# An MoE block with a linear-recurrence layer on one core: u is copied to the output in DRAM and the tiles' results are scattered onto it with the transfer's addition

## The chip, the cores and the metric

The kernel runs on one NeuronCore of one Trainium2 chip. The metric is the device time of one launch in microseconds, lower is better. Times are medians of three runs; the rows come from one further execution that the hardware profiler recorded.

In the rows PE is TensorE's matrix multiplications and PEld its weight loads, DVE is VectorE, ACT is ScalarE, POOL is GpSimd, and SP is the engine whose queue issues most plain transfers. `L501` is line 501 of the kernel.

## The reference

```python
x = L0_attn_u                              # (16, 512, 256) float32: 8192 tokens of 256 numbers
xn = _layernorm(x, axis=-1)                # (x - mean) / sqrt(var + 1e-5)
x = x + attn(xn) + ffn(xn)

# attn: a linear recurrence of 64 states along the sequence
Bu = einsum('bld,nd->bln', u, B_w)         # u is xn here
h[t] = sigmoid(log_lambda) * h[t-1] + Bu[t]     # written with an FFT in the reference
y = einsum('bln,dn->bld', h, C_w) + D * u

# ffn: 8 experts, each token goes to its best expert if it is among that expert's first `cap`
dispatch = one_hot(argmax(softmax(aff))) * (ranks < cap)
for e in range(8):
    xi = inputs * dispatch[..., e]         # a row of zeros for every other token
    out += gelu(xi @ W1[e] + b1[e]) @ W2[e] + b2[e]
```

## The kernel before

The kernel has two stages, each written engine by engine, with semaphores between the engines. The order within an engine is the order of the code.

**First stage, a loop over the 16 sequences (batches) of 512 tokens.** SP loads u into `xu_(b)`, four pieces (`Q` = 4) of 128 tokens side by side; VectorE takes means and variances (`moments`, `variance`, `rstd_of`); ScalarE writes the normed rows `xn_(b)` (`normal`); PE transposes them (`turn`), multiplies them by the state and router weights `bwk` (`states_in`), VectorE runs the recurrence over the columns (`states`), and PE multiplies the states by C (`states_out`). VectorE's `add_y` adds that product to `xu_(b)`, which from then on holds the base rows: everything that the output has besides the experts' part. SP stores the normed rows to `xn_rows` and the base rows to `base_rows` in DRAM, two batches at a time (`xn_store`, `base_store`).

The base rows of before are u + D * xn + y. u itself isn't read again for this: it is xn * deviation + mean. VectorE computes the deviation `dev` per token (line 1030), POOL forms `dxn` = D + dev for the four pieces (line 411, four instructions a batch) and multiplies it by xn into `xu_(b)` (line 416, four a batch), and the mean comes in through one more state row: PE transposes the means into row 0 of the states' product (line 754, four a batch), its decay is set to zero, and row 0 of `ct` is ones. So there are 65 state rows, and the router's 8 rows stand at row 96.

In the same loop SP loads the sixteen halves of the experts' weights (`raw_in(n)`, 1 MiB each, a ring of four buffers), ScalarE sums their magnitudes (`weight_sum`) and splits off a float16 part (`high_part`), PE spreads the sums (`bound`, line 782), and VectorE makes the scales (`weight_scales`) and the remaining part (`low_part`). The split weights go to the places of rows that have been stored (`home_free` waits for that). SP's queue is one written list of stores and loads, each with its waits ahead of it.

After the loop the router's decisions are turned into a list of slots: 39 tiles (`NT`) of 256 tokens, each of one expert, padded with indices beyond the last row.

**Second stage, a loop over the 39 tiles.** POOL gathers the tile's normed rows (`rows_in`, line 463, two transfers of 128 rows each), PE transposes them (`rows_t`, line 882), multiplies them by W1 (`up`, lines 900 to 902) and by W2 (`down`, lines 929 to 931), ScalarE applies gelu, VectorE splits the hidden values (`h_parts`, line 1376), drains the product (`drained`) and adds the base rows (`result`, lines 1415 and 1422), which POOL has gathered (line 511). POOL then scatters the rows to the output (`out_and_base`, line 501, two transfers a tile). For the last two tiles the base rows are gathered into the buffer of normed rows (`last_base`, line 475), and the results leave from there (lines 501 and 487). A small POOL instruction (`gate`, line 402) stands after each wait. POOL's turn m takes the normed rows of tile m, the scatter of tile m-7 and the base rows of tile m-5, in this order; the turn begins when PE has transposed tile m-2. So there are 32 turns with all six transfers (m from 7 to 38).

Of the kernel before, what the change touches and what calls it, by code (L numbers as in the profile page):

```python
# [11 lines left out]
P = 128  # L12


def moe_ssm_kernel(nc, u, log_lambda, B_w, C_w, D_w, waff, W1, b1, W2, b2, threshold, out, xn_dram, base_dram, num_dram):
# [14 lines left out]
    NB = N + 1  # L30
    AT = 96
    NE = AT + E
# [17 lines left out]
    out_rows = out.rearrange("b s d -> (b s) d")  # L50
    w1_v = W1.rearrange("e (k p) f -> e p k f", p=P)
# [3 lines left out]
    with ExitStack() as ctx:  # L55
# [40 lines left out]
        h_act = part(bwt, NT + 1, 4 * E)  # L96
# [6 lines left out]
        tile_expert = part(bwt, 0, NT).bitcast(I32)  # L103
# [39 lines left out]
        dxn = part(work, 3 * QD, QD)  # L143
# [28 lines left out]
        dev = a_rows[:, 5 * T:6 * T]  # L172
# [16 lines left out]
        st_c = ring[:, o + D:o + D + K * NB].rearrange("p (k n) -> p k n", k=K)  # L189
# [19 lines left out]
        def psum(name, cols):  # L209
# [17 lines left out]
            "p_early", "p_late", "consts", "pe_const", "dve_const", "act_const", "lam_exp",  # L227
            "x_in0", "x_in1", "x_in2", "x_in3", "x_in4", "x_in5", "x_in6", "x_in7", "x_in8",
            "w_in0", "w_in1", "w_in2", "w_in3", "w_late0", "w_late1",
            "ve_ok", "std", "rstd_ok", "dev_ok", "xn_ok", "xt_ok", "xt_out", "bu_ok", "scan_ok", "num_ok", "y_ok", "dx_ok", "base_ok",  # L230
# [37 lines left out]
        def xn_free(eng, i):  # L268

            eng.wait_ge(xn_out[i], 16)  # L270
            eng.wait_ge(s["dx_ok"], 2 * (2 * i + 2))
            eng.wait_ge(s["xt_ok"], K * (2 * i + 2))
# [11 lines left out]
        def _(sp):  # L284
# [25 lines left out]

            for b in range(2):
                sp.dma_start(xu_(b), u_v[:, b, :]).then_inc(s[f"x_in{b}"], 16)
# [39 lines left out]
            raw_in(12)  # L352
            base_store(6)
            raw_in(13)
            raw_in(14)
# [14 lines left out]
        def _(pool):  # L370
# [34 lines left out]
            for b in range(B):  # L405

                pool.wait_ge(s["dev_ok"], b // 2 + 1)
                wait(pool, s["dx_ok"], 2 * b)
                pieces = [slice(q * D, (q + 1) * D) for q in range(Q)]
                for q, x in enumerate(pieces):  # L410
                    last = g.tensor_scalar(dxn[:, x], d_bc[:], dev[:, b * Q + q:b * Q + q + 1], 1.0, ALU.add, ALU.mult)
                last.then_inc(s["dx_ok"], 1)
                pool.wait_ge(s["xn_ok"], b + 1)
                pool.wait_ge(s["dx_ok"], 2 * b + 1)
                for x in pieces:
                    last = g.tensor_tensor(xu_(b)[:, x], xn_(b)[:, x], dxn[:, x], ALU.mult)  # L416
                last.then_inc(s["dx_ok"], 1)
# [63 lines left out]
            def out_and_base(t_out, t_base, ro, rb, gate_no):  # L481
                if isinstance(t_out, int) and t_out == NT - 1:
                    for h in range(2):
# [7 lines left out]
                                             bounds_check=bound, oob_is_err=False).then_inc(sc[ro % 2], 16)  # L491
# [7 lines left out]
                if is_tile(t_out):  # L499
                    for h in range(2):  # L500
# [4 lines left out]
                                             bounds_check=bound, oob_is_err=False).then_inc(sc[ro % 2], 16)  # L505
# [19 lines left out]

            for n in range(8):
# [19 lines left out]
        def _(act):  # L546
# [4 lines left out]
            act.dma_start(st_c[:, :, 1:NB], C_w.rearrange("(k p) n -> p k n", p=P)).then_inc(s["p_early"], 16)  # L551
            act.dma_start(lam[1:NB, 0:1], log_lambda).then_inc(s["p_early"], 16)
# [49 lines left out]
            act.wait_ge(s["consts"], 1)  # L602
            a.activation(lam[0:NB, 1:2], lam[0:NB, 0:1], ACT.Exp, scale=-1.0).then_inc(s["lam_exp"], 1)
# [25 lines left out]
            act.wait_ge(s["dx_ok"], 2 * B)  # L629
# [3 lines left out]
            a.activation(small[:, 62:63], lam_c, ACT.Gelu)  # L633
            weight_sum(EARLY, junk_late)
# [899 lines left out]
```

## Time and profile before

| what | value |
|---|---|
| median of 3 runs | 619.64 us (618.97 to 619.64) |
| profiled execution | 621.26 us, its span 619.5 us |
| granted TensorE clock, mean of the span | 0.963 of full speed |
| busy share of the span | PE 94%, DVE 69%, ACT 70%, POOL 69% |
| data moved | 72.63 MB |

The span is the stretch that the trace covers, from the first to the last instruction; the profiled execution's own time has 1.76 us more around it. Busy shares are means over both stages. PE's busy time counts pipelined multiplications with modelled ends.

### The profile page before, as it was taken

How to read it: one execution, taken by the hardware profiler on the slowest of the kernel's cores; microseconds unless marked ns; L12 is line 12 of the kernel's file. 1: busy time of each engine (PE TensorE's matmuls, PEld its weight loads, DVE VectorE, ACT ScalarE, POOL GpSimd, SP SyncE). 2: the span in 40 equal slices, each digit the busy share in tenths (PEclk: the TensorE clock that was granted, in tenths of full speed). 3: DMA queues.
4: the chain of work that ended last, by engine and by line, in shares of the span. 5: the costliest groups of instructions: out<-in, count | busy, mean ns of one | idle time of the engine just before them, and what ended most of it. 6: DMA issues, size and time to landing. Idle time of an engine off the chain costs nothing.

```text
span 619.5 us, 16611 instructions
## 1 busy us (share of the span) xinstructions
PE 583.8 (94%) x4661; PEld 501.4 (81%) x4662; DVE 426.0 (69%) x843; ACT 432.8 (70%) x783; POOL 425.9 (69%) x621
## 2 busy tenths in 40 slices
PE   2998888999789999999999999999999999999995
PEld 1675666777679998889898998989889898988984
DVE  5789989798978988875365655655555555464654
ACT  4887769856879977785667667576666757667570
POOL 2897885801065525888888878777777877878883
PEclk9997869897989999999999999999999999999998
DMA  8994885737310315412222212122111212211120
GB/s 302 411 402 161 272 271 176 256 128 257 137 52 19 121 35 171 138 55 62 72 75 84 83 54 65 50 76 69 60 56 53 79 39 68 63 55 34 51 65 13
DMA packets 33589, 72.63 MB, mean 117 GB/s; under 512 B 6520, under 2 KB 19089, under 8 KB 33553
## 3 DMA queue, kind: packets, MB, share of 16 engines
q1 hardware_dynamic: 21488, 46.67, 21.2%
q0 software_dynamic: 11232, 25.20, 13.2%
q10 hardware_dynamic: 832, 0.31, 0.2%
q8 instruction: 19, 0.31, 0.2%
q14 instruction: 18, 0.14, 0.1%
HBM read 50.64 MB, written 27.00 MB: 125 GB/s over the span
## 4 chain that ended last, share of the span: by engine, by line
PE 70%; DVE 10%; issue 6%; POOL 5%; DMA 4%; ACT 3%; DVEq 0%; SPq 0%; POOLq 0%; ACTq 0%
PE ps_bu L929 10%; PE ps_bu L930 10%; PE ps_bu L931 10%; PE ps_t L900 5%; PE ps_t L902 5%; PE ps_y L902 5%; PE ps_y L901 5%; PE ps_y L900 5%; PE ps_t L901 5%; DMA xn_rows<-area 3%; PE ps_y L768 3%; PE ps_bu L752 2%; POOL out L501 2%; ACT area L567 1%; PE ps_num L882 1%
## 5 line engine op out<-in xcount | busy, mean ns | idle before, releaser
L1376 DVE SCALAR_TENSOR_TENSOR ring<-ring,h_scale 128x512 f16<-128x512 f32 x156 | 114.0, 750 | 84.2 <-ACT ring L694 79.7
L929 PE MATMUL ps_bu<-area,ring 128*128 x616 | 167.9, 273 | 0.4 <-issue 0.3
L930 PE MATMUL ps_bu<-area,ring 128*128 x616 | 167.9, 273 | 0.0
L931 PE MATMUL ps_bu<-area,ring 128*128 x616 | 167.9, 273 | 0.0
L694 ACT ACTIVATE ring<-ring,bwt 128x512 f16<-128x512 f32 x144 | 103.9, 722 | 27.5 <-ACT ring L686 27.5
L511 POOL DMA_INDIRECT work<-base_rows,idx_b x74 | 90.3, 1220 | 17.1 <-issue 14.9
L686 ACT ACTIVATE ring<-ps_t,b1t,inv_in 128x256 f32<-128x256 f32 x156 | 78.6, 556 | 33.0 <-PE ps_t L902 24.2
L463 POOL DMA_INDIRECT work<-xn_rows,idx_x x70 | 80.5, 1150 | 25.1 <-issue 24.5
L501 POOL DMA_INDIRECT out<-ring,idx_b x74 | 82.6, 1116 | 17.4 <-issue 12.4
L900 PE MATMUL ps_t<-work,area 128*128 128x256 f16 x312 | 85.1, 273 | 1.7 <-ACT work L595 1.7
L901 PE MATMUL ps_y<-work,area 128*128 128x256 f16 x312 | 85.0, 273 | 0.0
L902 PE MATMUL ps_y<-work,area 128*128 128x256 f16 x312 | 85.0, 273 | 0.0
L902 PE MATMUL ps_t<-work,area 128*128 128x256 f16 x312 | 85.0, 273 | 0.0
L900 PE MATMUL ps_y<-work,area 128*128 128x256 f16 x312 | 85.0, 273 | 0.0
L901 PE MATMUL ps_t<-work,area 128*128 128x256 f16 x312 | 85.0, 273 | 0.0
L402 POOL TENSOR_TENSOR small<-ones 128x1 f32<-128x1 f32 x153 | 46.9, 307 | 49.5 <-PE ps_g L882 15.1
L686 ACT ACTIVATE ring<-ps_y,b1t,inv_in 128x256 f32<-128x256 f32 x156 | 78.1, 552 | 0.0
L929 PEld LDWEIGHTS ps_bu<-area,ring 128*128 128x128 f16 x616 | 60.3, 98 | 7.8 <-issue 0.9
L930 PEld LDWEIGHTS ps_bu<-area,ring 128*128 128x128 f16 x616 | 60.3, 98 | 7.3
L931 PEld LDWEIGHTS ps_bu<-area,ring 128*128 128x128 f16 x616 | 60.3, 98 | 6.9
L416 POOL TENSOR_TENSOR area<-area,work 128x256 f32<-128x256 f32 x64 | 55.0, 891 | 3.6 <-ACT area L567 1.8
L1415 DVE SCALAR_TENSOR_TENSOR ring<-ring,work 128x256 f32<-128x256 f32 x74 | 32.5, 481 | 35.0 <-DMA work<-base_rows,idx_b 34.8
(298 smaller groups left out, 1085.9 us busy)
## 6 DMA issues: line engine op xcount, KB each, us to landing
ring<-L_ffn_W SPq DMA_DIRECT2D x14, 1024.0 KB, 6.4
xn_rows<-area SPq DMA_DIRECT2D x8, 1024.0 KB, 8.8
base_rows<-area SPq DMA_DIRECT2D x8, 1024.0 KB, 7.2
area<-L_attn_u SPq DMA_DIRECT2D x7, 1024.0 KB, 19.1
work<-L_ffn_W SPq DMA_DIRECT2D x3, 1024.0 KB, 5.7
area<-L_ffn_W SPq DMA_DIRECT2D x3, 1024.0 KB, 5.2
work<-base_rows,idx_b POOLq DMA_INDIRECT x74
out<-ring,idx_b POOLq DMA_INDIRECT x74
```

Of the source, the lines that this page charges most:

```text
L463: g.indirect_dma_start(out=xg[r % 2][:, h * D:(h + 1) * D], out_offset=None, in_=xn_dram, in_offset=bass.IndirectOffsetOnAxis(ap=idx_all[: ...
L501: g.indirect_dma_start(out=out_rows, out_offset=bass.IndirectOffsetOnAxis(ap=(idx_x if ending(t_out) else idx_b)[:, 2 * ro + h:2 * ro + h ...
L511: g.indirect_dma_start(out=bg[rb % 2][:, h * D:(h + 1) * D], out_offset=None, in_=base_dram, in_offset=bass.IndirectOffsetOnAxis(ap=idx_b[ ...
L686: ins = a.activation(h32[:, c * W:(c + 1) * W], ps_h[qt][:, c % CQ * W:(c % CQ + 1) * W], ACT.Gelu, bias=b1t[:, bass.ds(e * C + c, 1)], sc ...
L694: a.activation(hhi[p][:, cs], h32[:, cs], ACT.Copy, scale=h_act[:, bass.ds(e * 4 + qt, 1)]).then_inc(s["f_hhi"], 1)
L900: t.matmul(dst, wh, xhi[p][:, k, :], start=(k == 0), stop=False)
L901: t.matmul(dst, wh, xlo[p][:, k, :], start=False, stop=False)
L902: last = t.matmul(dst, wl, xhi[p][:, k, :], start=False, stop=(k == K - 1))
L929: t.matmul(dst, hh, wh, start=(c == 0), stop=False)
L930: t.matmul(dst, hh, wl, start=False, stop=False)
L931: last = t.matmul(dst, hl, wh, start=False, stop=(c == C - 1))
L1376: v.scalar_tensor_tensor(out=hlo[p][:, cs], in0=h32[:, cs], scalar=h_scale[:, bass.ds(e, 1)], in1=hhi[p][:, cs], op0=ALU.mult, op1=ALU.sub ...
```

## The change

Base rows become D * xn + y. The deviation, `dxn`, the means' transposes and the extra state row go, so there are 64 state rows with the router's right behind them. POOL multiplies xn by D directly. u is copied from DRAM to DRAM into the output by eight transfers of 1 MiB on SP's queue, placed between the weight loads 7 and 14 and the stores among them; POOL waits for all eight before its first scatter. Every scatter of the second stage carries the addition, so the result's rows are added to u where it lies. `h_act` and `tile_expert`, which shared the memory of the state weights, get their own.

```diff
-    NB = N + 1
-    AT = 96
-    NE = AT + E
+    NE = N + E
...
+    out_wide = out.rearrange("b (r m) d -> (b r) (m d)", m=4)
+    u_wide = u.rearrange("b (r m) d -> (b r) (m d)", m=4)
...
+            def u_to_out(i):
+                rows = slice(i * 2 * P, (i + 1) * 2 * P)
+                sp.dma_start(out_wide[rows, :], u_wide[rows, :]).then_inc(s["u_out"], 16)
...
             raw_in(7)
+            u_to_out(0)
             xn_store(4)
             raw_in(8)
+            u_to_out(1)
             base_store(3)
             raw_in(9)
+            u_to_out(2)
             xn_store(5)
             raw_in(10)
+            u_to_out(3)
             base_store(4)
             xn_store(6)
             raw_in(11)
+            u_to_out(4)
             base_store(5)
             xn_store(7)
             raw_in(12)
+            u_to_out(5)
             base_store(6)
+            u_to_out(6)
             raw_in(13)
+            u_to_out(7)
             raw_in(14)
             base_store(7)
             raw_in(15)
...
-            link(g.memset(lam[0:1, 0:1], 0.0))
-            link(g.memset(bwt[:, :], 0.0))
-            link(g.memset(st_c[:, :, 0:1], 1.0))
...
-                pool.wait_ge(s["dev_ok"], b // 2 + 1)
-                wait(pool, s["dx_ok"], 2 * b)
-                pieces = [slice(q * D, (q + 1) * D) for q in range(Q)]
-                for q, x in enumerate(pieces):
-                    last = g.tensor_scalar(dxn[:, x], d_bc[:], dev[:, b * Q + q:b * Q + q + 1], 1.0, ALU.add, ALU.mult)
-                last.then_inc(s["dx_ok"], 1)
                 pool.wait_ge(s["xn_ok"], b + 1)
-                pool.wait_ge(s["dx_ok"], 2 * b + 1)
-                for x in pieces:
-                    last = g.tensor_tensor(xu_(b)[:, x], xn_(b)[:, x], dxn[:, x], ALU.mult)
+                for q in range(Q):
+                    x = slice(q * D, (q + 1) * D)
+                    last = g.tensor_tensor(xu_(b)[:, x], xn_(b)[:, x], d_bc[:], ALU.mult)
                 last.then_inc(s["dx_ok"], 1)
...
-                                             bounds_check=bound, oob_is_err=False).then_inc(sc[ro % 2], 16)
+                                             bounds_check=bound, oob_is_err=False,
+                                             compute_op=ALU.add).then_inc(sc[ro % 2], 16)
...
+            pool.wait_ge(s["u_out"], 8 * 16)
...
-            act.wait_ge(s["dx_ok"], 2 * B)
             a.copy(a_rows, ps_t[:, 0:S]).then_inc(s["rows_ok"], 1)
...
+            act.wait_ge(s["dx_ok"], B)
             weight_sum(EARLY, junk_late)
...
                 for k in range(K):
-                    t.matmul(ps_bu[b % 2][0:NE, :], bwk[:, k, :], xnt[b % 2][:, k, :], start=(k == 0), stop=(k == K - 1))
-                for q in range(Q):
-                    last = t.transpose(every_q(ps_bu[b % 2][0:1, :], q), mv[:, 2 * (b * Q + q):2 * (b * Q + q) + 1], ident[:])
+                    last = t.matmul(ps_bu[b % 2][0:NE, :], bwk[:, k, :], xnt[b % 2][:, k, :], start=(k == 0), stop=(k == K - 1))
                 last.then_inc(s["bu_ok"], 1)
...
-                v.tensor_tensor(dev[:, c0:c1], r_, v_, ALU.mult).then_inc(s["dev_ok"], 1)
...
-                dve.wait_ge(s["dx_ok"], 2 * b + 2)
+                dve.wait_ge(s["dx_ok"], b + 1)
                 v.tensor_tensor(xu_(b), ps_y[:, :], xu_(b), ALU.add).then_inc(s["base_ok"], 1)
```

## Rows read from the trace of the kernel before

**Rows 1.** Busy time by stretch (us): PE, PEld, DVE, ACT, POOL, clock, DMA share, GB/s.

```profile
46.50:108.50 62.00, 54.78 (x218) 39.43 (x218) 57.10 (x141) 49.22 (x69) 47.04 (x63) 0.81 0.67 220
77.50:170.50 93.00, 83.84 (x374) 64.28 (x374) 83.02 (x179) 71.12 (x129) 38.53 (x59) 0.85 0.59 204
400.00:500.00 100.00, 100.00 (x918) 90.05 (x917) 56.67 (x93) 65.68 (x118) 77.40 (x112) 1.00 0.21 65
```

**Rows 2.** Timeline of POOL in the second stage: start, duration, line, operation, idle before.

```profile
400.47 0.19 POOL L402 TENSOR_TENSOR small<-ones 128x1 f32<-128x1 f32 x1 [0.54 <-PE ps_g L882]
...
407.74 1.44 POOL L511 DMA_INDIRECT work<-base_rows,idx_b  x1 [0.15 <-issue]
409.48 1.45 POOL L511 DMA_INDIRECT work<-base_rows,idx_b  x1 [0.31 <-issue]
411.41 0.19 POOL L402 TENSOR_TENSOR small<-ones 128x1 f32<-128x1 f32 x1 [0.48 <-PE ps_num L882]
...
419.24 1.07 POOL L511 DMA_INDIRECT work<-base_rows,idx_b  x1 [0.15 <-issue]
```

**Rows 3.** Chain that ended last, near the end: first and last of eight scatters.

```profile
568.69 1.03 POOL out L501
...
594.92 1.49 POOL out L501
```

**Rows 4.** Groups of instructions from 30 to 140 us.

```profile
L411 POOL TENSOR_SCALAR work<-d_bc,work 128x256 f32<-128x256 f32 x52 | 27.0, 538 | 15.1 <-DVE work L1030 13.2 <-POOL area L416 1.9
...
L754 PE MATMUL ps_bu<-ident,work 128*1 128x128 f32 x56 | 8.8, 282 | 0.0
...
L1030 DVE TENSOR_TENSOR work<-rstd,work 128x8 f32<-128x8 f32 x6 | 0.9, 157 | 0.0
```

**Rows 5.** The same chain, first stage: first and last of five pieces.

```profile
54.22 0.78 PE ps_bu L754 x4
...
127.31 0.45 PE ps_bu L754 x4
```

**Rows 6.** Waits from 0 to 180 us: total, times, longest.

```profile
POOL work L411 <- DVE work L1030: 13.2, 4, 6.3
...
DVE wmax L1045 <- PE ps_g L782: 5.1, 6, 2.0
```

**Rows 7.** Timeline of VectorE, one row of each stage.

```profile
44.59 0.72 DVE L1026 TENSOR_TENSOR work<-work 128x8 f32<-128x8 f32 x1
...
407.48 0.75 DVE L1376 SCALAR_TENSOR_TENSOR ring<-ring,h_scale 128x512 f16<-128x512 f32 x1 [1.07 <-ACT ring L694]
```

**Rows 8.** DMA traffic from 20 to 40 us.

```profile
DMA packets 2259, 8.23 MB, mean 412 GB/s; under 512 B 255, under 2 KB 255, under 8 KB 2256
```

**Rows 9.** Timeline of SP's queue: base stores 4 and 7, loads 12 and 15.

```profile
105.70 0.36 SPq L309 DMA_DIRECT2D base_rows<-area  x1
...
137.16 0.37 SPq L301 DMA_DIRECT2D ring<-L_ffn_W  x1
...
159.80 0.37 SPq L309 DMA_DIRECT2D base_rows<-area  x1
163.78 0.37 SPq L301 DMA_DIRECT2D area<-L_ffn_W  x1
```

**Rows 10.** Timelines of ScalarE and PE where these transfers are needed.

```profile
120.86 2.00 ACT L589 ACTIVATE area<-ring,scale_w 128x2048 f16<-128x2048 f32 x1
...
176.38 3.62 PE L811 MATMUL ps_bu<-area,gelu_b 128*128 128x256 f32 x16
```

**Rows 11.** DMA issues, 104 to 119 and 136 to 170 us: median to landing.

```profile
base_rows<-area SPq DMA_DIRECT2D x2, 1024.0 KB, 8.1
...
area<-L_ffn_W SPq DMA_DIRECT2D x1, 1024.0 KB, 5.2
```

**Rows 12.** Last scatters: their queue from 608 us, and POOL's timeline.

```profile
q0 software_dynamic: 192, 0.00, 1.1%
...
612.73 0.99 POOL L487 DMA_INDIRECT out<-work,idx_x  x1 [0.16 <-POOL small L402]
```

More of the change, by code:

```diff
@@ L94, in moe_ssm_kernel @@
         h_scale = sb("h_scale", E)
-        h_act = part(bwt, NT + 1, 4 * E)
+        h_act = sb("h_act", 4 * E)
         inv_out = sb("inv_out", E)
@@ L102, in moe_ssm_kernel @@
         end9 = sb("end9", E + 1)
-        tile_expert = part(bwt, 0, NT).bitcast(I32)
+        tile_expert = sb("tile_expert", NT, I32)
         idx_x = sb("idx_x", 8, I32)
@@ L188, in moe_ssm_kernel @@
         st_b = ring[0:N, o:o + D]
-        st_c = ring[:, o + D:o + D + K * NB].rearrange("p (k n) -> p k n", k=K)
+        st_c = ring[:, o + D:o + D + K * N].rearrange("p (k n) -> p k n", k=K)
         st_w = ring[0:E, o + 2 * D:o + 3 * D]
@@ L270, in xn_free @@
             eng.wait_ge(xn_out[i], 16)
-            eng.wait_ge(s["dx_ok"], 2 * (2 * i + 2))
+            eng.wait_ge(s["dx_ok"], 2 * i + 2)
             eng.wait_ge(s["xt_ok"], K * (2 * i + 2))
@@ L504, in out_and_base @@
                                              in_=(xg if ending(t_out) else og)[ro % 2][:, h * D:(h + 1) * D], in_offset=None,
-                                             bounds_check=bound, oob_is_err=False).then_inc(sc[ro % 2], 16)
+                                             bounds_check=bound, oob_is_err=False,
+                                             compute_op=ALU.add).then_inc(sc[ro % 2], 16)
                 if is_tile(t_base) and not ending(t_base):
@@ L742, in _ @@
             for k in range(K):
-                t.transpose(ps_bu1[0:NB, 128 + k * P:128 + (k + 1) * P], st_c[:, k, :], ident[:])
+                t.transpose(ps_bu1[0:N, 128 + k * P:128 + (k + 1) * P], st_c[:, k, :], ident[:])
             for k in range(K):
@@ L759, in routed @@
                 for q in range(Q):
-                    last = t.transpose(ps_num[:, q * P + b * E:q * P + (b + 1) * E], every_q(hs[b % 2][AT:NE, :], q),
-                                       ident[AT:NE, AT:NE])
+                    last = t.transpose(ps_num[:, q * P + b * E:q * P + (b + 1) * E], every_q(hs[b % 2][N:NE, :], q),
+                                       ident[N:NE, N:NE])
                 last.then_inc(s["num_ok"], 1)
@@ L767, in states_out @@
                 for q in range(Q):
-                    last = t.matmul(ps_y[:, q * D:(q + 1) * D], every_q(hs[b % 2][0:NB, :], q), ct[0:NB, :],
+                    last = t.matmul(ps_y[:, q * D:(q + 1) * D], every_q(hs[b % 2][0:N, :], q), ct[0:N, :],
                                     start=True, stop=True)
@@ L1092, in _ @@
             dve.wait_ge(s["pe_const"], 1)
-            dve.wait_ge(s["consts"], 1)
-            v.tensor_copy(bwk[:, :, 1:NB], ps_bu1[:, 0:K * N].rearrange("p (k n) -> p k n", k=K))
-            v.tensor_copy(ct[0:NB, :], ps_bu1[0:NB, 128:128 + D])
-            link(v.tensor_copy(bwk[:, :, AT:NE], ps_bu1[:, 384:384 + K * E].rearrange("p (k n) -> p k n", k=K)))
-            v.tensor_tensor(watsq.rearrange("p (k n) -> p k n", k=K), bwk[:, :, AT:NE], bwk[:, :, AT:NE], ALU.mult).then_inc(s["dve_const"], 1)
-            dve.wait_ge(s["lam_exp"], 1)
-            link(v.tensor_scalar(lam[0:NB, 2:3], lam[0:NB, 1:2], 1.0, None, ALU.add))
-            link(v.reciprocal(lam[0:NB, 3:4], lam[0:NB, 2:3]))
-            link(v.memset(lam[0:1, 3:4], 0.0))
+            v.tensor_copy(bwk[:, :, 0:N], ps_bu1[:, 0:K * N].rearrange("p (k n) -> p k n", k=K))
+            v.tensor_copy(ct[0:N, :], ps_bu1[0:N, 128:128 + D])
+            link(v.tensor_copy(bwk[:, :, N:NE], ps_bu1[:, 384:384 + K * E].rearrange("p (k n) -> p k n", k=K)))
+            v.tensor_tensor(watsq.rearrange("p (k n) -> p k n", k=K), bwk[:, :, N:NE], bwk[:, :, N:NE], ALU.mult).then_inc(s["dve_const"], 1)
+            dve.wait_ge(s["lam_exp"], 1)
+            dve.wait_ge(s["consts"], 1)
+            link(v.tensor_scalar(lam[0:N, 2:3], lam[0:N, 1:2], 1.0, None, ALU.add))
+            link(v.reciprocal(lam[0:N, 3:4], lam[0:N, 2:3]))
             def setup():
```

13 lines of the change are left out of this document (5 added, 8 removed).

## The prediction

> **What bounds the kernel now.** I read the page first: TensorE is busy for 94% of the span (the table above), but that is a mean over two stages, so the next view is the table by stretches [rows 1]. In the main loop of the first stage (46.5 to 108.5 us) VectorE is the fullest engine, 57.1 of 62.0 us; PE has 54.8 at a granted clock of 0.81 (some of the time at 1.2 GHz, the rest at 2.4), POOL 47.0. From 400 to 500 us PE has 100.0 of 100.0 us at clock 1.00 (2.4 GHz) and POOL 77.4, which looks like a quarter of room. The timeline of POOL says otherwise [rows 2]. One turn of its loop (a tile) starts with the gate at 400.47 and ends with the second base gather at 409.48 + 1.45 = 410.93; the next gate starts at 411.41. Six indirect transfers with about 0.3 us ahead of each, the gates and the index copies fill 10.46 of 10.94 us, so POOL's room is about 0.45 us a tile. Last I read the chain of waits at the end [rows 3]: from the scatter at 568.69 to the one at 594.92 it runs on POOL without a break, through eight scatters, and then through the last gather of base rows.
>
> So the kernel has a first stage bound mostly by VectorE, a second bound by PE with POOL 0.45 us behind it, and a tail bound by POOL. The change relieves POOL in the first stage and loads it in the second and the tail.
>
> **First stage, removed.** (a) The four transposes of the mean per batch (line 754): 56 in the main loop with 282 ns each [rows 4], pipelined to 0.44 to 0.78 us per batch; the chain of waits passes through them in five batches, 2.6 us in sum [rows 5]. VectorE is next in line: it waits 5.1 us in all for PE's bounds (line 782), which come after the transposes [rows 6], so an earlier PE is used. But where PE itself waits for the add at line 1041, nothing is won. Bounds 0 and 2.6; I take 2.0. (b) VectorE's product at line 1030: six in the loop with 157 ns [rows 4], 0.9 us on an engine that is 92% busy; bounds 0 and 0.9; I take 0.7. (c) POOL's 64 multiplications (line 411): 52 in the loop with 538 ns [rows 4]. The view of waits has no row in which the add at line 1041 waits for POOL, and POOL waits 13.2 us for line 1030 itself [rows 6]: POOL has room here, so their removal is worth 0. They could be worth something through contention: at 44.59 us a 128x8 operation of VectorE takes 0.72 us [rows 7], where line 1030 takes 0.157 for the same size, and the two behind it are as long, so some 1.5 us are lost; but POOL runs line 416 there (tensor times tensor), which stays. 0, with 1.5 as the other bound. Sum of the stage: -2.7 us, bounds 0 and -5.0. Narrower weights (104 to 72 columns), the dropped memsets and the moved wait of ScalarE: no row shows them on the path, 0.
>
> **First stage, added: eight copies of 1 MiB from DRAM to DRAM** on SP's queue, from just behind weight load 7 (`raw_in(7)`) to just ahead of load 14. None waits for a semaphore, but whatever SP issues next stands behind them. A stretch full of loads and stores moves 412 GB/s [rows 8], which is 2.55 us for 1.05 MB; if reading and writing take turns, 5.1 us. Eight cost 20 to 41 us of the DMA engines, which are 59% busy from 77.5 to 170.5 us [rows 1], so 38 us are free. The tight places: base store 4 is issued at 105.70 [rows 9] behind copy 3 and is needed at 120.86, when ScalarE overwrites its home [rows 10]; it lands after 8.1 us now [rows 11], after 13.2 with a slow copy, 2 us early. Later, weight load 12 is issued at 137.16 and three copies follow with loads 13 and 14 and a store: 4 x 2.55 + 3 x 5.1 = 25.5 us, so the queue is empty at 162.7; base store 7, issued at 159.80 and landed 3.98 us later now, then lands about 3 us late, and weight load 15, which waits for it and leaves at 163.78 [rows 9], arrives at 172 instead of 169.0 (5.2 us on its way [rows 11]). PE wants it at 176.38 [rows 10]. Cost 0; what hides the copies is this room of 4 us, and if a copy took 8 us it would be gone and about 5 us lost.
>
> **Second stage, changed: the 78 scatters add.** The base gathers stay, their rows only hold other values, and the data that a plain scatter moves is small, so the question is how long POOL is held by an adding scatter. No row shows one. Call the extra time d. Lower bound 0: four last scatters move no rows at all (0.00 MB) and still hold POOL for 0.99 us [rows 12], against 1.03 for a full one [rows 3], so the time does not follow the bytes. Upper bound by transfers: each row is now read at its destination as well, three transfers instead of two, and if the whole time followed them d would be half of 1.03, 0.5 us. Farther up, if the addition were set up like a second indirect transfer, d would be that of a gather, 1.07 [rows 2]. That row is far: an addition needs no second list of indices. The near rows leave 0 to 0.5, and I take 0.3, a little above the middle, since the nearest row is the full scatter's own, whose two transfers per row become three.
> The Trainium skill (DMA: Bandwidth & Descriptors, section SWDGE vs HWDGE vs iDMA) speaks against the change: accumulating transfers are GpSimd's alone, and software there computes a read and a write descriptor for each operation. By an estimate from that page d would be near 0.5 and the time near 640; no row of this trace shows it.
>
> What d does: in the loop 2d per tile against 0.45 of room. With 0.3 the excess is 0.15 us in each of the 32 turns with six transfers: 4.8 us, and since POOL then never waits, the delay reaches the tail in full. In the tail, eight scatters stand on the chain up to the last base gather and four behind it [rows 3, 12]: 12 x 0.3 = 3.6 us. What waits behind a late POOL is VectorE at line 1415 (base rows), then its line 1376, then PE's last down product.
>
> **Sum.** Made against the profiled execution, 621.26 us (span 619.50 and 1.76 around it), which is 1.62 above the median of the runs shown: -2.7 + 0 + 4.8 + 3.6 = +5.7, so 627.0 there and 625.3 us against the median of 619.64.
>
> **Rivals.**
> *The scatter holds POOL no longer than before* (d below 0.2, hidden in the 0.45): only the first stage's gain stays, 619.64 - 2.7 = 616.9 us. For it: the empty scatters with the time of full ones. Against it: an addition has a third transfer per row. It decides up to 2d = 0.45 in the loop, with 12d eating the gain; the signs change near d = 0.22. Chance 0.34.
> *The loop absorbs the excess.* A base gather that starts at 407.74 while VectorE runs line 1376 (407.48 to 408.23 [rows 7]) takes 1.44 us; one that starts at 419.24, between two such operations, takes 1.07 [rows 2]. When scatters grow, the starts shift; if both gathers then fell into gaps, 2 x 0.37 us more would be free, 1.19 of room in all, and d = 0.3 would cost only the tail: 619.64 - 2.7 + 3.6 = 620.5 us. The Trainium skill (SBUF — State Buffer, section Who interferes with whom) has this as a rule: VectorE with two inputs in SBUF and GpSimd share a port pair as a lock, and whoever starts second waits; the rows agree, 0.37 us each. Against it: line 1376 recurs every 1.8 us (0.75 and an idle 1.07 [rows 7]), so a shift out of one runs into the next. Chance 0.12.
> *The adding scatter costs half as much again or more.* d = 0.5: 0.55 x 32 + 6.0 - 2.7 = +20.9, 640.5 us; d = 1.07: 1.69 x 32 + 12.8 - 2.7 = +64.2, 684 us. Chance 0.14.
> *The copies are slow* (8 us): +5 in place of 0 with d small, about 622. Chance 0.03.
>
> **How the numbers follow.** The forecast (d between 0.2 and 0.45) has 0.37, hardly more than the first rival: 625.3 us, its own range 619 (12 x 0.2 - 2.7, the loop still hidden) to 637 (0.45 x 32 + 5.4 - 2.7). The range for 8 in 10 goes from 615 (first rival with most of the bound of 5.0) to 641 (the third rival's near end); what is left out is most of the third rival and the far end of the first, under 0.2. A measurement of this kernel tells about 0.2%, 1.2 us, from no change. Faster: 0.33 of the first rival, 0.03 of the others, 0.36. The same: 0.05 of the second, 0.04 of the others, 0.09. Slower: the rest, 0.55.
>
> **What would show it.** Scatters of lines 499 to 503 on POOL with a mean above 1.3 us, gates that follow the base gather without a wait, PE below 100% from 400 to 500 us, and VectorE waiting longer at line 1415 would confirm the middle. The first stage is right if the first row transposes of the second stage (line 882) come 2 to 4 us earlier. I am wrong if the scatters still take 1.0 to 1.1 us, or if ScalarE or PE waits for a weight load behind the copies.

## The result and the profile after

The changed kernel takes 645.78 us (median of four runs, 645.70 to 647.71) against 619.61 us for the kernel before beside it (618.97 to 619.64): a ratio of 1.0422, 95% interval 1.0398 to 1.0446. The profiled execution took 645.84 us, its span is 643.9. Line numbers have moved: the scatters are line 503 (the last two 488), the base gathers 514 (the last four 476), the gates 409, the gathers of normed rows 464, the result on VectorE 1414 and 1421, the h products 1375.

The page first: the shares by engine of the chain that ended last, before and after, and the queue of POOL's transfers after (packets, MB, share of 16 engines).

```profile
PE 70%; DVE 10%; issue 6%; POOL 5%; DMA 4%; ACT 3%; DVEq 0%; SPq 0%; POOLq 0%; ACTq 0%
...
POOL 39%; issue 25%; PE 14%; DVE 11%; DMA 4%; ACT 3%; SPq 3%; POOLq 1%; DVEq 0%; ACTq 0%
...
q0 software_dynamic: 18720, 25.21, 20.6%
```

The end of the kernel is now set by POOL, not only in the tail. The queue had 11232 packets before for the same 25.2 MB, and 234 indirect transfers, 48 each; with 156 gathers still at 48, the 78 adding scatters have 144 each.

Groups of POOL (count, busy us, mean ns; then the idle time ahead of them): the base gathers and the scatters before, then three groups after.

```profile
L511 POOL DMA_INDIRECT work<-base_rows,idx_b x74 | 90.3, 1220 | 17.1 <-issue 14.9
...
L501 POOL DMA_INDIRECT out<-ring,idx_b x74 | 82.6, 1116 | 17.4 <-issue 12.4
...
L503 POOL DMA_INDIRECT out<-ring,idx_b x74 | 128.4, 1735 | 17.4 <-issue 12.5 <-POOL idx_b L500 4.6 <-POOL small L409 0.3
L514 POOL DMA_INDIRECT work<-base_rows,idx_b x74 | 81.6, 1103 | 17.2 <-issue 15.7 <-POOL small L409 1.1
...
L417 POOL TENSOR_TENSOR area<-area,d_bc 128x256 f32<-128x256 f32 x64 | 55.1, 891 | 62.3 <-ACT area L571 50.5 <-DMA thr_bc<-L_ffn_affinity_threshold 11.8
```

Scatters went from a mean of 1116 ns to 1735. The base gathers became shorter, 1220 to 1103. The last line is the first stage: POOL's multiplications by (1 + d) are gone, and POOL now waits 50.5 us for ScalarE's line 571 instead.

Busy time by stretch, with the columns of [rows 1]; the first three lines answer to its lines, and the last two are one stretch after and before.

```profile
46.50:108.50 62.00, 52.65 (x190) 35.92 (x190) 56.54 (x138) 48.98 (x69) 32.82 (x32) 0.80 0.86 290
77.50:170.50 93.00, 80.03 (x340) 58.88 (x341) 81.74 (x166) 68.36 (x122) 24.61 (x34) 0.83 0.80 284
...
400.00:500.00 100.00, 100.00 (x918) 90.04 (x917) 53.39 (x94) 66.11 (x120) 82.58 (x110) 1.00 0.33 62
...
300.00:320.00 20.00, 16.42 (x139) 14.13 (x138) 7.95 (x15) 8.70 (x17) 16.49 (x24) 0.91 0.36 63
...
300.00:320.00 20.00, 20.00 (x185) 18.02 (x184) 11.39 (x20) 12.61 (x24) 16.07 (x25) 1.00 0.23 69
```

In the first stage POOL is freed (47.0 to 32.8 us in the first stretch), the DMA engines are fuller (0.59 to 0.80 in the second), and PE and VectorE do about what they did. From 400 to 500 us PE is still at 100.0. From 280 us on it stands still in two places only: 3.6 us around 310 us, and in the tail. In the stretch around 310 us the granted clock also falls to 0.91; both together leave 139 matmuls in place of 185, 46 at 0.108 us or 5.0 us of PE's work.

The waits say whom the late POOL holds up (total us, times, longest); the first line is that of before.

```profile
DVE ring L1415 <- DMA work<-base_rows,idx_b: 34.8, 19, 7.0
...
DVE ring L1414 <- DMA work<-base_rows,idx_b: 160.1, 33, 8.3
...
PE ps_bu L930 <- DVE ring L1375: 17.2, 2, 13.6
```

VectorE waited 34.8 us for base rows before. It works in order, so its h products (line 1375) stand behind that wait, and PE's down products behind them.

**Where the 24.4 us of span went.** The starts of the gathers of normed rows on POOL mark its turns. Before, early in the loop and late in it (first gather of each turn; the last four lines are the tail):

```profile
271.74 1.12 POOL L463 DMA_INDIRECT work<-xn_rows,idx_x  x1
...
281.06 1.05 POOL L463 DMA_INDIRECT work<-xn_rows,idx_x  x1 [0.45 <-issue]
...
554.20 1.05 POOL L463 DMA_INDIRECT work<-xn_rows,idx_x  x1 [0.40 <-issue]
...
565.12 1.05 POOL L463 DMA_INDIRECT work<-xn_rows,idx_x  x1 [0.40 <-issue]
566.47 1.42 POOL L463 DMA_INDIRECT work<-xn_rows,idx_x  x1 [0.30 <-issue]
...
598.18 1.02 POOL L511 DMA_INDIRECT work<-base_rows,idx_b  x1 [0.31 <-issue]
...
609.49 0.19 POOL L402 TENSOR_TENSOR small<-ones 128x1 f32<-128x1 f32 x1 [4.25 <-DVE work L1396]
...
614.11 0.99 POOL L487 DMA_INDIRECT out<-work,idx_x  x1 [0.16 <-issue]
```

And after, one late turn with its four transfers, and the same points of the tail:

```profile
276.22 1.04 POOL L464 DMA_INDIRECT work<-xn_rows,idx_x  x1 [0.45 <-issue]
...
287.02 1.04 POOL L464 DMA_INDIRECT work<-xn_rows,idx_x  x1 [0.45 <-issue]
...
570.66 1.04 POOL L464 DMA_INDIRECT work<-xn_rows,idx_x  x1 [0.40 <-issue]
...
573.56 1.63 POOL L503 DMA_INDIRECT out<-ring,idx_b  x1 [0.17 <-issue]
575.50 1.61 POOL L503 DMA_INDIRECT out<-ring,idx_b  x1 [0.30 <-issue]
...
580.94 1.04 POOL L464 DMA_INDIRECT work<-xn_rows,idx_x  x1 [0.40 <-issue]
582.29 1.41 POOL L464 DMA_INDIRECT work<-xn_rows,idx_x  x1 [0.30 <-issue]
...
618.45 1.03 POOL L514 DMA_INDIRECT work<-base_rows,idx_b  x1 [0.31 <-issue]
...
629.85 0.19 POOL L409 TENSOR_TENSOR small<-ones 128x1 f32<-128x1 f32 x1 [2.30 <-DVE work L1395]
...
636.26 1.55 POOL L488 DMA_INDIRECT out<-work,idx_x  x1 [0.16 <-issue]
```

The last line answers to [rows 12], the scatters to [rows 3]. Before, a turn at 271.74 takes 9.32 us and one at 554.20 takes 10.92. PE needs 10.92 for a tile: the late turns are at PE's pace, the early ones at POOL's own. POOL was late and caught up. How late: with turns of 10.92 throughout, the 28 turns up to 565.12 would have begun at 259.4, and they began at 271.74, so POOL was 12.4 us behind. The eleven turns from there to 379.8 us, most of them about 9.65, sum to 108.0 us, where PE's pace would have made 120.1: it made up 12.1, some 1.27 in a plain turn, and then ran at PE's pace. After, a turn of 9.65 has two scatters that are 0.59 longer (1.62 against 1.03), 10.83; that leaves 0.1 us a turn to catch up with, and the 28 turns from 276.22 us on have a mean of 10.88. Of the 12.4 us hardly more than 1 is made up.

The account: the loop's first gather is 0.8 us later (191.7 against 190.9); from there to the gather of the last tile it takes 389.2 instead of 374.2 (15.0: 3.7 more before 276 us, 11.3 not made up); from 566.47 to the last base gather 31.7 becomes 36.2 (4.5: eight scatters at 0.59 are 4.7); from there to the gate of the last tile 11.3 and 11.4 (0.1); to the last scatter 4.6 becomes 6.4 (1.8: three scatters); and from the last scatter to the end of the span 5.4 becomes 7.6 (2.2: the last scatter itself, 0.56, and a later landing). Sum 24.4.

### The profile page after: what moved, and what is told of

Its sections match the earlier page's. It is cut to its first block, busy times and chain, and to the rows that moved or that the text cites. A ratio compares the mean times of both kernels' runs of the same rounds, so it can differ in the third digit from the quotient of the medians.

```text
span 643.9 us, 16382 instructions
## 1 busy us (share of the span) xinstructions
PE 585.5 (91%) x4597; PEld 496.0 (77%) x4598; DVE 415.8 (65%) x834; ACT 431.7 (67%) x783; POOL 424.0 (66%) x554
## 4 chain that ended last, share of the span: by engine, by line
POOL 39%; issue 25%; PE 14%; DVE 11%; DMA 4%; ACT 3%; SPq 3%; POOLq 1%; DVEq 0%; ACTq 0%
POOL out L503 15%; POOL work L514 10%; POOL work L464 6%; POOL small L409 5%; PE ps_y L769 3%; DMA xn_rows<-area 3%; SPq L284 2%; DVE area L1041 1%; ACT area L571 1%; POOL idx_b L500 1%; PE ps_g L812 1%; ACT work L584 1%; PE ps_bu L930 1%; DVE area L1064 1%; PE ps_bu L931 1%
## 5 line engine op out<-in xcount | busy, mean ns | idle before, releaser
L930 PE MATMUL ps_bu<-area,ring 128*128 x616 | 169.7, 275 | 17.6 <-DVE ring L1375 17.2
L931 PE MATMUL ps_bu<-area,ring 128*128 x616 | 169.7, 275 | 0.0
L932 PE MATMUL ps_bu<-area,ring 128*128 x616 | 169.7, 275 | 0.0
L503 POOL DMA_INDIRECT out<-ring,idx_b x74 | 128.4, 1735 | 17.4 <-issue 12.5
L1414 DVE SCALAR_TENSOR_TENSOR ring<-ring,work 128x256 f32<-128x256 f32 x74 | 32.7, 484 | 160.1 <-DMA work<-base_rows,idx_b 160.1
L697 ACT ACTIVATE ring<-ring,h_act 128x512 f16<-128x512 f32 x144 | 104.0, 722 | 27.1 <-ACT ring L689 26.0
L1375 DVE SCALAR_TENSOR_TENSOR ring<-ring,h_scale 128x512 f16<-128x512 f32 x156 | 107.9, 748 | 14.7 <-issue 12.9
L417 POOL TENSOR_TENSOR area<-area,d_bc 128x256 f32<-128x256 f32 x64 | 55.1, 891 | 62.3 <-ACT area L571 50.5
L464 POOL DMA_INDIRECT work<-xn_rows,idx_x x70 | 77.0, 1100 | 25.4 <-issue 25.0
L514 POOL DMA_INDIRECT work<-base_rows,idx_b x74 | 81.6, 1103 | 17.2 <-issue 15.7
L409 POOL TENSOR_TENSOR small<-ones 128x1 f32<-128x1 f32 x153 | 58.9, 385 | 41.2 <-PE ps_g L883 12.1
```

Of the source, the lines that this page charges most:

```text
L464: g.indirect_dma_start(out=xg[r % 2][:, h * D:(h + 1) * D], out_offset=None, in_=xn_dram, in_offset=bass.IndirectOffsetOnAxis(ap=idx_all[: ...
L503: g.indirect_dma_start(out=out_rows, out_offset=bass.IndirectOffsetOnAxis(ap=(idx_x if ending(t_out) else idx_b)[:, 2 * ro + h:2 * ro + h ...
L514: g.indirect_dma_start(out=bg[rb % 2][:, h * D:(h + 1) * D], out_offset=None, in_=base_dram, in_offset=bass.IndirectOffsetOnAxis(ap=idx_b[ ...
L697: a.activation(hhi[p][:, cs], h32[:, cs], ACT.Copy, scale=h_act[:, bass.ds(e * 4 + qt, 1)]).then_inc(s["f_hhi"], 1)
L930: t.matmul(dst, hh, wh, start=(c == 0), stop=False)
L931: t.matmul(dst, hh, wl, start=False, stop=False)
```

## Experiments

Two accounts compete. **Theory 1 (the lag):** POOL enters the loop late and can make up 1.27 us a turn as long as its scatters are plain; adding ones use up this room, so the lag it starts with reaches the end, and the scatters of the tail add their 0.59 each. **Theory 2 (the prediction's form):** each turn with adding scatters loses, for good, what exceeds a room of 0.45 us. They say nearly the same of the whole (the prediction's own formula with 0.59 gives 27.7 us) and differ in which tiles lose it. Others: the eight copies, the altered first stage, and the addition's traffic rather than POOL's time. Four kernels each shared a chip with runs of the kernel before; these had medians of 620.6, 619.63 and 620.3 us in the three groups.

### The change without the addition

All of the change, but the scatters are plain; the output lacks u.

```
-    bounds_check=bound, oob_is_err=False,
-    compute_op=ALU.add).then_inc(sc[ro % 2], 16)
+    bounds_check=bound, oob_is_err=False).then_inc(sc[ro % 2], 16)
```

> The changed kernel with the scatters' addition taken out again (copies of u, the leaner first stage and everything else stay; the output then lacks u). If the addition costs POOL the whole loss (theory one): scatters back at 1.0 to 1.1 us, POOL's turns near 9.6 us until it has caught up, time 617 to 620 us. If the copies or the new first stage hold part of the loss (rival): above 622 us.

Measured 619.58 us, ratio 0.9987 (0.9962 to 1.0012): the time of before. The scatters are back at 1121 ns, the early turns at 9.33 to 9.86. So the whole loss is the addition's, and the leaner first stage is worth between -2.4 and +0.7 us.

### The addition without the rest

The kernel before with the same scatters made adding; its copies and base rows are as before, so it adds onto whatever the output holds.

```
-    bounds_check=bound, oob_is_err=False).then_inc(sc[ro % 2], 16)
+    bounds_check=bound, oob_is_err=False,
+    compute_op=ALU.add).then_inc(sc[ro % 2], 16)
```

> The kernel before, with nothing but the addition put on its scatters (it adds onto whatever the output buffer holds, so the output isn't the reference's). Theory one: the whole loss is here, 643 to 648 us, the scatters 1.6 to 1.75 us. Rival (copies or first stage): below 635 us.

Measured 644.35 us, ratio 1.0387 (1.0361 to 1.0413); scatters 1770 ns. Nothing of the first stage is needed for the loss.

### The change without the copies

The eight transfers of u to the output and the wait for them are left out; the scatters add onto whatever the output holds.

```
-            u_to_out(0)
...
-            u_to_out(7)
...
-            pool.wait_ge(s["u_out"], 8 * 16)
```

> The changed kernel without the eight copies of u and the wait for them (the additions go onto whatever the output buffer holds). If the copies are hidden: 644 to 646 us and the second stage's first transposes within 1 us of 179.3 us. If they ate the first stage's gain: 2 us or more earlier there.

Measured 643.19 us, ratio 1.0379 (1.0342 to 1.0416), beside 1.0422 (1.0398 to 1.0446) with them. The intervals overlap, while the DMA share from 77.5 to 170.5 us falls from 0.80 to 0.57. The copies are not the cause of the loss. That they cost nothing isn't shown: the time is 1 us under the 644 to 646 expected, and the second stage's first transposes come at 176.68 us, 2.7 us earlier than after, which was the sign named for copies that eat the first stage's gain. But in the run with tiles 29 to 38, which has the copies, they come at 176.55 us, so one profile of each can't tell.

### Adding scatters and no base gathers

The kernel before, but its first stage stores the base rows, u among them, straight into the output; the scatters of all tiles but the last two add onto them, and the 74 base gathers of the loop are gone. VectorE's result is one operation in place of two steps, since the base rows needn't be added there. The lines below are the store, a base gather that goes and the new result; the scatters carry `compute_op=ALU.add` as in the change.

```
-    base_v = base_dram.rearrange("(b p q) d -> p b (q d)", p=P, q=Q)
+    base_v = out.rearrange("b (p q) d -> p b (q d)", q=Q)
...
-    g.indirect_dma_start(out=bg[rb % 2][:, h * D:(h + 1) * D], out_offset=None, in_=base_dram,
...
+    last = v.scalar_tensor_tensor(out=og[p][:, hs_], in0=yr[p][:, hs_],
+                                  scalar=mask_slot[:, bass.ds(j * 2 + h, 1)], in1=c_bc[:, :],
+                                  op0=ALU.mult, op1=ALU.add)
```

> The kernel before with its base rows (with u and mean) stored straight to the output, the scatters of all tiles but the last two adding onto them, and no gathers of base rows but those of the last two tiles; no copies. POOL's turn has four transfers instead of six, so it should have room although the scatters add. Theory one: turns wait for PE soon, PE full, 616 to 621 us. If an adding scatter harms by something other than POOL's time (its traffic, a slow landing that holds the buffers): above 625 us.

Measured 619.22 us, ratio 0.9988 (0.9966 to 1.0011). POOL's groups in this kernel:

```profile
L506 POOL DMA_INDIRECT out<-ring,idx_b x74 | 121.4, 1640 | 17.2 <-issue 15.7
...
L402 POOL TENSOR_TENSOR small<-ones 128x1 f32<-128x1 f32 x116 | 40.4, 348 | 126.0 <-PE ps_g L877 57.8 <-PE ps_num L877 47.2 <-DVE ring L1410 12.1
```

Seventy-four scatters add at 1640 ns and cost nothing: with two gathers fewer in a turn, POOL waits for PE 105 us in all (57.8 + 47.2). Adding is no loss by itself where POOL's turn has room. It also is no gain: PE sets the pace (100.00 of 100 us from 400 to 500). As VectorE has less to do here too and no base rows to wait for in the loop, this run doesn't single out POOL's time; the one with one product on POOL below does.

### Only the first tiles add

```
+    adding = [True]
...
-    compute_op=ALU.add).then_inc(sc[ro % 2], 16)
+    compute_op=ALU.add if adding[0] else ALU.bypass).then_inc(sc[ro % 2], 16)
...
+    with pool.Fori(2, 5) as i:
...
+    adding[0] = False
+    with pool.Fori(5, NT // 4) as i:
```

> The kernel after, but only the scatters of tiles 0 to 12 add; those of tiles 13 to 38 write plainly (their output rows lack u). Theory 1 (a lag that is made up): GpSimd starts its loop some 12 us behind TensorE; with plain scatters it makes up 1.27 us a turn (9.65 against TensorE's 10.92), with adding ones about nothing. Here the lag stands until tile 13 and is then made up in about 10 plain turns, so of the 25 us of loss only a stall of TensorE of up to 4 us around 300 to 320 us can stay: 620 to 626 us against some 620 of before. Theory 2 (the prediction's: each adding turn costs what exceeds a room of 0.45 us, for good): 13 turns of 1.2 - 0.45 us are 9.8 us, so about 630. If the loss were simply proportional to the adding scatters, 13/39 of 25 us: 628.

Measured 625.80 us (623.15 to 632.35), ratio 1.0088 (1.0064 to 1.0112): 5.5 us, inside theory 1's bounds at their upper end, below the 628 and 630 of the others. The profile (of the slowest of these runs) has turns of 10.6 to 11.7 us from 277 to 387 us and 9.6 to 9.9 in the next six, so the lag is made up as soon as the scatters are plain. What stays is PE's stall:

```profile
300.00:320.00 20.00, 15.85 (x123) 13.07 (x121) 8.76 (x16) 8.21 (x15) 16.69 (x23) 0.83 0.35 60
```

4.2 us of idle, and at a granted clock of 0.83 only 123 matmuls where the kernel before does 185: 62 at 0.108 us, 6.7 us of PE's work late in this slowest run, and PE has no room to make that up.

### Only the last 26 tiles add

The same with the values swapped: tiles 13 to 38 add.

> The kernel after, but only the scatters of tiles 13 to 38 add; those of tiles 0 to 12 write plainly (their output rows lack u). Theory 1: the plain turns before tile 13 make up most of the 12 us, what is left (3 to 5 us) stays, and the 12 adding scatters behind the last turn cost 0.6 us each, 7.2 us: 627 to 633 us. Theory 2: (1.2 - 0.45) us in each of 20 turns and 7.2 us behind them, 22 us: about 642. Proportional: 26/39 of 25 us, 637. Under theory 1 the losses of this run and of the one with the early tiles add up to clearly less than the 25 us of all tiles.

Measured 629.03 us, ratio 1.0130 (1.0088 to 1.0172). Theory 1 had 627 to 633, theory 2 about 642. The turns from 273 to 350 us, ahead of the adding ones, are 9.3 to 9.9 us; the loop loses 1.9 us and the tail 7.7 (table below).

### Half of the scatters add

```
-    compute_op=ALU.add).then_inc(sc[ro % 2], 16)
+    compute_op=ALU.add if h == 0 else ALU.bypass).then_inc(sc[ro % 2], 16)
```

> The kernel after, but of each tile's two scatters only the first adds (the second's output rows lack u). Theory 1: a turn of GpSimd is 9.65 + 0.6 us, which still makes up 0.65 us a turn on TensorE's 10.92, so the 12 us are gone after some 18 of the 30 turns, and only the 6 adding scatters behind the last turn show: 623 to 628 us. Theory 2: (0.6 - 0.45) us in each of 32 turns and 3.6 us behind them: about 629. Proportional: half of 25 us, 632 to 633.

Measured 628.28 us, ratio 1.0134 (1.0096 to 1.0171). The time doesn't tell the two theories apart: it is 0.3 us above theory 1's 623 to 628 and within its error of theory 2's 629. The trace speaks for theory 1. The turns are 10.3 to 10.4 us for long stretches and then 10.83 and 11.00 in turn, PE's pace, from about 460 us; so the lag is made up here too, more slowly. PE has its stall around 310 us (142 matmuls in place of 185, 43 at 0.108 us or 4.6 us of work), which is about the whole of the loop's loss of 4.8 us; theory 2 would have the same 4.8 spread over the turns.

### Plain scatters and idle products on POOL

The change with plain scatters, and two products of 128x128 on POOL into unused tiles behind 76 of the 78 scatters; the output lacks u.

```
+    for spare in (ct, d_bc)[h][:, 0:P], (ct, d_bc)[h][:, P:2 * P]:
+        g.tensor_tensor(spare, ones16[:], ones16[:], ALU.mult)
```

> The kernel after with plain scatters (the output lacks u), but GpSimd issues two products of 128x128 into unused tiles behind each scatter of the output (behind 76 of the 78), about 0.6 us, what an adding scatter takes longer; nothing waits for them. If the loss is GpSimd's time alone: the time of the kernel after, 640 to 648 us, when the two products take 0.6 us together, and up to 10 us more if they take 0.8. If it is the addition's traffic (the packets of its queue, memory): 619 to 622 us, as with plain scatters.

Measured 671.32 us, ratio 1.0831 (1.0789 to 1.0873). The products took longer than estimated: 0.76 us a pair alone and 1.59 where they met VectorE, so a turn is 11.9 us, past PE's 10.92. PE is no longer full (95.75 of 100 us from 400 to 500). It shows what a turn above PE's costs, but isn't the comparison that was meant; the one-product run below is.

### Only tiles 13 to 28 add

```
     adding[0] = True
     with pool.Fori(5, NT // 4) as i:
...
+    adding[0] = False
```

> The kernel after, but only the scatters of tiles 13 to 28 add (the output rows of the other tiles lack u). Theory 1 (a lag that is made up): the 12 plain tiles ahead make up most of the 12 us, the 16 adding ones keep what is left (3 to 5 us), and the last turns are plain and make that up: 620 to 624 us, so that the three parts of the tiles (0 to 12, 13 to 28, 29 to 38) together lose some 15 us, and the whole 25. Theory 2 (0.75 us for good in each adding turn): 16 turns, 12 us, so 632. Proportional, 16/39 of 25 us: 630.

Measured 620.11 us, ratio 1.0010 (0.9981 to 1.0040): sixteen tiles of adding scatters for nothing. Theory 2 had 632, proportional loss 630. One turn of it, on POOL, and PE from 400 to 500 us:

```profile
432.66 1.04 POOL L464 DMA_INDIRECT work<-xn_rows,idx_x  x1 [0.45 <-issue]
...
435.71 2.01 POOL L503 DMA_INDIRECT out<-ring,idx_b  x1 [0.16 <-POOL idx_b L500]
438.02 1.57 POOL L503 DMA_INDIRECT out<-ring,idx_b  x1 [0.30 <-issue]
...
443.56 1.04 POOL L464 DMA_INDIRECT work<-xn_rows,idx_x  x1 [0.45 <-issue]
```

```profile
400.00:500.00 100.00, 100.00 (x918) 90.04 (x917) 54.83 (x92) 66.68 (x120) 82.58 (x110) 1.00 0.34 64
```

The scatters take 2.01 and 1.57 us here and the turn is still 10.90. With the lag mostly made up, a turn of adding scatters fits into PE's.

### Only the last ten tiles add

Tiles 29 to 38, by the same switch behind the loop.

> The kernel after, but only the scatters of tiles 29 to 38 add (the output rows of the others lack u). Theory 1: the lag is made up before; the first adding turns still have TensorE's pace to hide in, and the some 12 scatters behind the last gathers of rows cost 0.6 us each, 7 to 8 us: 626 to 629 us, as much or nearly as much as with tiles 13 to 38. Theory 2: 3 turns at 0.75 and 7.2 us, 629; it differs from theory 1 in what tiles 13 to 28 cost, not here.

Measured 625.41 us, ratio 1.0087 (1.0069 to 1.0105), 5.4 us, just under the expected 626 to 629. The loop takes 374.3 us as before, the tail 60.7 against 54.4.

### Plain scatters and one product on POOL

One product behind each scatter in place of two; the output lacks u.

> The kernel after with plain scatters (the output lacks u), and one product of 128x128 on GpSimd into unused tiles behind each scatter of the output in place of the two of the run before: a turn of GpSimd should be 9.65 and some 1.2 us, at TensorE's 10.92, as with adding scatters. If GpSimd's time alone makes the loss, the time is that of the kernel after, 640 to 648 us, though nothing is added; if the addition's traffic has a part in it, clearly less, down to 620.

Measured 639.72 us (638.04 to 644.69), ratio 1.0293 (1.0275 to 1.0311). One turn of POOL:

```profile
441.66 1.05 POOL L464 DMA_INDIRECT work<-xn_rows,idx_x  x1 [0.45 <-issue]
...
444.72 1.42 POOL L504 DMA_INDIRECT out<-ring,idx_b  x1 [0.16 <-POOL idx_b L501]
446.17 0.78 POOL L511 TENSOR_TENSOR ct<-ones 128x128 f32<-128x128 f16 x1
447.12 1.28 POOL L504 DMA_INDIRECT out<-ring,idx_b  x1 [0.17 <-issue]
448.43 0.41 POOL L511 TENSOR_TENSOR d_bc<-ones 128x128 f32<-128x128 f16 x1
...
452.68 1.05 POOL L464 DMA_INDIRECT work<-xn_rows,idx_x  x1 [0.45 <-issue]
```

The turn is 11.02 us with nothing added anywhere, and the loop loses 17.8 us where the kernel after loses 15.0; VectorE waits 156.7 us for base rows (160.1 after). This profile is of the slowest of the five runs (644.69 us); without the 5 us by which it lies above their median, the loop's loss would be some 13 us, an estimate. POOL's time alone makes a loss of this size; the addition's traffic isn't needed for it, though a part of 1 or 2 us for it isn't ruled out. The tail is 58.9 us against 63.0 after: the products behind the last scatters are on no path, and the adding scatter's later landing is missing.

### The scatter by itself

The change, but the first scatter of each tile has only 64 rows (the other 64 aren't written), adding for one tile and plain for the next; the second adds with 128.

```
-    ap=(idx_x if ending(t_out) else idx_b)[:, 2 * ro + h:2 * ro + h + 1], axis=0),
+    ap=(idx_x if ending(t_out) else idx_b)[0:(P // 2 if h == 0 else P), 2 * ro + h:2 * ro + h + 1], axis=0),
...
-    compute_op=ALU.add).then_inc(sc[ro % 2], 16)
+    compute_op=ALU.bypass if h == 0 and ro % 2 else ALU.add).then_inc(sc[ro % 2], 16)
```

> The kernel after, but the first scatter of each tile has only the first 64 of the 128 rows (the other 64 are not written), adding for even tiles and plain for odd ones; the second adds with 128 rows as before. It sizes the scatter itself. If its time on GpSimd follows the rows that are offered (each row's index is worked through): some 0.5 to 0.75 us plain and 0.8 to 1.1 us adding with 64 rows, against 1.03 and 1.62 with 128. If it is a fixed price of the instruction: 1.0 and 1.6 us with 64 rows too. The time of the whole, some 615 to 630 us in the first case and that of the kernel after less 12 adding turns' halves in the second, some 635, follows from it.

Its one run took 635.37 us; some 635 was expected for a fixed price of the instruction. Four of its scatters on POOL's timeline (start, duration):

```profile
552.65 0.96 POOL L503 DMA_INDIRECT out<-ring,idx_b  x1 [0.17 <-issue]
...
562.34 1.48 POOL L503 DMA_INDIRECT out<-ring,idx_b  x1 [0.17 <-issue]
...
590.39 1.02 POOL L503 DMA_INDIRECT out<-ring,idx_b  x1 [0.17 <-issue]
591.72 1.62 POOL L503 DMA_INDIRECT out<-ring,idx_b  x1 [0.30 <-issue]
```

In the order of the lines: plain 64 rows 0.96, adding 64 rows 1.48, plain 64 rows 1.02, adding 128 rows 1.62. Others take longer (1.3 plain and 1.8 to 1.9 adding with 64 rows are frequent), so these are the shortest of their kinds but for hundredths. Half the rows save 0.07 us plain and 0.14 us adding: the price is nearly fixed, about 1.0 plain and some 0.5 to 0.6 more for adding.

### The runs side by side

Loop: from the loop's first gather of normed rows on POOL to the first gather of the last tile; tail: from there to the end of the span (us, from each run's profile).

| scatters that add | first gather | loop | tail | ratio to before |
|---|---|---|---|---|
| none (kernel before) | 190.9 | 374.2 | 54.4 | 1 |
| none, changed first stage | 188.2 | 374.2 | 55.6 | 0.9987 |
| all (kernel after) | 191.7 | 389.2 | 63.0 | 1.0422 |
| all, first stage of before | 189.0 | 390.8 | 62.9 | 1.0387 |
| all, no copies | 187.7 | 390.5 | 62.8 | 1.0379 |
| all but two tiles, no base gathers | 192.8 | 373.8 | 53.6 | 0.9988 |
| tiles 0 to 12 | 192.2 | 382.6 | 55.7 | 1.0088 |
| tiles 13 to 28 | 187.8 | 374.3 | 55.9 | 1.0010 |
| tiles 29 to 38 | 187.6 | 374.3 | 60.7 | 1.0087 |
| tiles 13 to 38 | 191.7 | 376.1 | 62.1 | 1.0130 |
| half of each tile | 189.0 | 379.0 | 57.1 | 1.0134 |
| none, one product | 191.8 | 392.0 | 58.9 | 1.0293 |

Loops and tails are of single executions. Those of tiles 0 to 12 (632.35 us), of tiles 13 to 38 (631.80) and of one product (644.69) are the slowest of their runs, 6.6, 2.8 and 5.0 us above the medians from which the ratios come.

The three parts of the tiles lose 0.88 + 0.10 + 0.87 = 1.85%, 11.5 us; all together lose 26. A loss that belonged to each adding turn would add up. A lag that is made up wherever the scatters are plain doesn't.

## Why the prediction was wrong

The direction was right; the 645.78 us measured lie above the 625.3 forecast and above its range, 615 to 641. By its steps:

**What bounds the kernel.** PE in the second stage and POOL in the tail: right. "A second bound by PE with POOL 0.45 us behind it" is where the step failed that carried most. The 0.45 was read from turns at 400 to 411 us, which are at PE's pace; there POOL's idle time is small because its gathers stretch (1.44 where they meet VectorE, 1.07 where they don't [rows 2]), and some of its gates with them (0.76 at 418.33 us, where others have 0.19). POOL's own turn, read between 281 and 350 us, is about 9.65, so its room was 1.27. The rival "the loop absorbs the excess" had worked out 1.19 for it, and after the change the base gathers are indeed shorter, 1103 ns against 1220. The Trainium skill (SBUF — State Buffer, section Who interferes with whom) has a rule for those meetings: a VectorE instruction with two SBUF inputs contends with a GpSimd instruction that reads SBUF, for a port pair that is an exclusive lock. The trace agrees for the gathers, 1.44 us against 1.07. The long scatters look like such meetings too: in the kernel after, from 280 to 560 us, all 20 scatters of 1.84 to 2.03 us have VectorE's line 1375 running through their first 0.9 us, and of the 32 of 1.55 to 1.66 us one has. No run separates the two.

**What the room was in use for.** No part of the prediction, rivals included, saw that POOL starts the loop 12.4 us late and spends that room for ten turns to catch up. With a room of 1.27 and two scatters 0.59 longer, the loop should lose nothing by itself, as the run with tiles 13 to 28 shows. It loses 15.0 us because the room is used up twice. Where the prediction put 4.8 us (excess times 32 turns), 15.0 were measured. That its formula gives 27.7 us with 0.59 put in, close to the 26.2 measured, is a coincidence of two errors, the room and the lag: the same formula gives 12 us for tiles 13 to 28, and they cost 0.6 at a ratio of 1.0010.

**The adding scatter.** Predicted 0.3 longer, with 0.5 as the upper bound by transfers; measured 0.59 (1.03 to 1.62), 0.56 for the empty ones (0.99 to 1.55). The bound was wrong: it took the time to follow the transfers of data, while the rows themselves [rows 12] showed that it doesn't follow them. The third transfer of a row that the bound supposed isn't seen in the bytes that the profile counts either: 50.64 MB are read from HBM in the kernel before and in the run with the addition without the rest. What grew is packets, from 48 to 144 a scatter, and the run with 64 rows shows a price that barely depends on the rows. The Trainium skill (DMA: Bandwidth & Descriptors, section SWDGE vs HWDGE vs iDMA) has software on GpSimd compute the descriptors of the transfers that it issues. The trace agrees in that POOL itself is held longer, and the estimate that the prediction drew from that page, 0.5 and some 640 us, was nearer than the value taken.

**The tail.** Twelve scatters on the chain: right in place and number. Predicted 3.6 us; measured 8.6, of which eleven scatters at 0.59 are 6.5, and 2.2 the twelfth (0.56) with its later landing, which the prediction didn't price.

**The first stage.** Predicted -2.7 us; the change without the addition gives -0.8 (-2.4 to +0.7). PE's transposes and VectorE's product are gone, and the first row transposes of the second stage come at 179.34 us instead of 179.84, not 2 to 4 us earlier. The spread of the first gather over the profiles, 187.0 to 192.8 us, with 189.0 to 192.8 for the three with the first stage of before, is too large to price the single terms. That POOL's removed multiplications are worth 0 was right: POOL waits for ScalarE instead. The 0 for the copies isn't contradicted, but a cost of some 2 us isn't ruled out.

**The signs named ahead.** Scatters above 1.3 us and a longer wait at VectorE's result (34.8 to 160.1 us) came, and so did gates that follow the base gather without a wait, as in the turn from 276.22 us; PE below 100% from 400 to 500 us did not: a late POOL showed in a stall of 3.6 us at 310 us and then only at the end.

## What to carry to other kernels

Room on an engine is read from turns in which that engine sets the pace, not from those in which it follows another; the start-to-start times of one instruction over the whole loop show both, and turns that are shorter early than late mean that a lag is being made up. Added work on such an engine cost nothing here while its turn stayed under the bound one's and no lag was pending; where the turn came up to the bound one's, the lag that was still pending stayed. In the tail, where the engine sets the end itself, it costs its full price. If a transfer becomes dearer, look for one that it makes needless: adding scatters with no base gathers ran at the time of before, adding scatters with them 4% slower.

## What the runs showed of the hardware

An indirect scatter with addition held POOL for 1.62 us against 1.03, whether it moved 128 rows or none (1.55 against 0.99), and had 144 packets in its queue against 48. A short stall of PE can cost more than its length: in the run with the first tiles, 4.2 us of idle within 300 to 320 us came with a granted clock of 0.83 (1.00 before; part of the stretch was at 1.2 GHz) and 62 matmuls fewer, 6.7 us of work. It need not: in the run with the addition without the rest, 2.4 us of idle in the same stretch left the clock at 1.00 and cost 27 matmuls, 2.9 us.
